# Quantising the next chunk's input on GpSimd in the last phase of a fused attention and feed-forward kernel

## The chip, the cores and the metric

The kernel runs on one core of one Trainium2 chip. The metric is the device time of one execution in microseconds (us). The core has four engines that matter here: TensorE (PE in the profile), VectorE (DVE), ScalarE (ACT) and GpSimd (POOL). Each has its own instruction stream, works it off in order, and is held by semaphores.

## The reference, cut to what matters

Four blocks follow each other on x of 64 x 64 rows of 128 numbers: an attention over a context, a mixture of SwiGLU experts, a gated sum of eight ReLU experts, and a feed-forward block with quantised inputs. Each is `x = x + block(layernorm(x), ...)`. The change is in the fourth block:

```python
def _act_quant(x):
    scale = 127.0 / jnp.clip(jnp.max(jnp.abs(x), axis=-1, keepdims=True), 1e-05)
    return jnp.clip(jnp.round(x * scale), -128.0, 127.0) / scale
gate = jax.nn.silu(bitlinear(x, w_gate))       # bitlinear quantises x, and has w in {-1, 0, 1} * mean
up = bitlinear(x, w_up)                        # w_gate, w_up: 512 x 128
return bitlinear(gate * up, w_down)            # w_down: 128 x 512
```

## The kernel before

The 4096 rows of x stay in SBUF as 32 tiles of 128 rows. They are worked off in 8 chunks (`CHUNKS`) of 4 tiles (`CT`). Phase 4 is the fourth block. Its engines share one order of stages, written out in `Dense.run` and `Dense.body`; each engine takes from it the stages that it has work in. Chunk 0 is quantised while phase 3 ends. `run` then does chunk 0's products and, straight behind them, quantises chunk 1. Then `body(c)` is called for c = 1 to 8; the calls for 2 to 5 are a loop on the engines. `body(c)` works on several chunks at once:

- `up` (4 tiles, chunk c): PE makes the gate and up products into two rings of two banks each. ACT makes `sg` = Silu of the gate product times a factor `dgu` (L1801, two buffers). DVE multiplies it with the up product and the other factor (L1843) into `pr`, which lies in the old `pin_n`.
- Input of chunk c + 1: DVE finds the largest magnitude (`quant`: `Quant.largest`, L1374), turns it into the bound `a1` (L1376) and its inverse `r1` (L1378). ACT rounds four times 128x128 into `xr` (`rounded`, L1383). PE turns `xr` (`xT`, L1755), ACT copies it to `xqT` (L1794), and the next body's products read that. `scales` (L1388, DVE) makes `dgu` from `a1`.
- `largest` (chunk c, DVE): the largest magnitude of `pr` (L1848, 128x2048), the bound `a2` (L1850) and its inverse `r2` (L1852). `requant` (DVE) rounds `pr` into `qr`, four instructions (L1857).
- Chunk c - 1: PE turns `qr` (`turn`, L1768), ACT copies to `qT` (L1805), PE makes the down product (`down`, L1775). `factor` (DVE, L1861) makes `dd` from `a2`, before `largest` writes `a2` again.
- Chunk c - 2: ACT scales the down product into `y` (L1812, four instructions), GpSimd adds it to X (`add`, L1824), and SP stores X.
- `norm` (GpSimd, chunk c + 2): a power of -0.5 on 128x4 numbers (L156), subtract the mean (L157), multiply (L159). It waits for `xr` of the chunk before it.

The order of the stages in a body is

```python
for stage, j in (("up", 0), ("up", 1), ("up", 2), ("up", 3), ("turn", 0), ("turn", 1), ("down", 0), ("turn", 2), ...):
    ...   # after up 1: "quant" c + 1 and "add" c - 2; after up 3: "rounded" c + 1; after turn 1: "xT" c + 1
if downs:   do("factor", 0, c - 1)
if more:    do("scales", 0, c + 1)
if ups:     do("largest", 0, c)
if further: do("norm", 0, c + 2)
if ups:     do("requant", 0, c)
```

`adds` holds from body 2 on, `more` up to body 6, `further` up to body 5, `ups` up to body 7.

Of the kernel before, what the change touches and what calls it, by code (L numbers as in the profile page):

```python
# [25 lines left out]
P = 128  # L26
TILES = B * S // P
CT = 4
# [73 lines left out]
def kernel_program(nc, x, ctx_in, itok, Wq, Wk, Wv, Wo, bo, Wg, rbias, W1, W2, W3, Ws1, Ws2, Ws3,  # L102
                   p_in, p_out, w_gate, w_up, w_down, out, phases=4):
    top = ExitStack()
    with top:
# [1251 lines left out]
        class Quant:  # L1357


            def __init__(self, st):  # L1360
                self.xn, self.dev = sb(st, "xn4", [P, CT, D]), sb(st, "dev4", [P, CT, 1])
                self.xr = sb(st, "xr4", [P, CT, D])
                self.a1, self.r1, self.dgu = sb(st, "a1", [P, CT]), sb(st, "r1", [P, CT]), sb(st, "dgu", [P, 2, CT])
                self.s_xn, self.s_norm, self.s_r1, self.s_xr, self.s_dgu = (
                    sem(st, n) for n in ("s4_xn", "s4_norm", "s4_r1", "s4_xr", "s4_dgu"))

            def norm(self, pool, c):
                if not (isinstance(c, int) and c == 0):
                    pool.wait_ge(self.s_xr, c)
                normalise(pool, self.s_norm, self.dev, self.xn, c, self.s_xn)  # L1370

            def largest(self, dve, me, c):
# [4 lines left out]
                me.wait()  # L1377
                dve.reciprocal(self.r1[:, :], self.a1[:, :]).then_inc(self.s_r1, 1)  # L1378

            def rounded(self, act, c):  # L1380
                act.wait_ge(self.s_r1, c + 1)
                for j in range(CT):
                    ins = act.activation(self.xr[:, j, :], self.xn[:, j, :], ACT.Copy, bias=ROUND, scale=self.r1[:, j:j + 1])  # L1383
                ins.then_inc(self.s_xr, 1)

            def scales(self, dve):
                wide = [P, 2, CT]
                dve.tensor_tensor(self.dgu[:, :, :], self.a1[:, :].rearrange("p (a t) -> p a t", a=1).to_broadcast(wide),  # L1388
                                  mean_w[:, 0:2].rearrange("p (a t) -> p a t", t=1).to_broadcast(wide), ALU.mult).then_inc(self.s_dgu, 1)


# [280 lines left out]
        class Dense:  # L1672
# [107 lines left out]
            def on_scalar(self, act):  # L1780
                act.sem_inc(self.G.free, 2)
                act.sem_inc(self.T.free, 2)
                act.sem_inc(self.XT.free, 1)
                act.sem_inc(self.XT.full, 1)

                def do(stage, j, c):
                    n = c * CT + j
                    if stage == "rounded":
                        self.wait_positive(act, self.XT.full, c)
                        quant.rounded(act, c)  # L1790
                    elif stage == "xT":
                        self.wait_positive(act, self.U.full, c * CT)
                        self.XT.wait_full(act, c)
                        act.activation(self.xqT[:, :, :].rearrange("p t d -> p (t d)"), self.XT.bank(0)[:, :], ACT.Copy,  # L1794
                                       bias=-ROUND).then_inc(self.XT.free, 1)
                    elif stage == "up":
                        if j == 0:
                            act.wait_ge(quant.s_dgu, c + 1)
                        self.U.wait_free(act, n)
                        self.G.wait_full(act, n)  # L1800
                        act.activation(self.sg[:, j % 2, :], self.G.bank(j)[:, :], ACT.Silu, scale=quant.dgu[:, 0, j:j + 1]).then_inc(self.G.free, 1)  # L1801
                    elif stage == "turn":
                        act.wait_ge(self.s_down, n + 1)
                        self.T.wait_full(act, n)
                        act.activation(self.qT[:, j, :], self.T.bank(j)[:, :], ACT.Copy, bias=-ROUND).then_inc(self.T.free, 1)  # L1805
                    elif stage == "add":
                        act.wait_ge(self.s_down, n + 2 * CT)
                        act.wait_ge(self.s_dd, c + 1)
                        act.sem_inc(self.s_turn, 1)
                        self.wait_positive(act, self.s_added, c)  # L1810
                        for q in range(CT):
                            ins = act.activation(self.y[:, q, :], bank[6][:, q * D:(q + 1) * D], ACT.Copy, scale=self.dd[:, q:q + 1])  # L1812
                        ins.then_inc(self.s_scaled, 1)
                return do

            def on_gpsimd(self, pool):
                def do(stage, j, c):
                    rows4 = bass.ds(c * CT, CT)
                    if stage == "norm":
                        quant.norm(pool, c)  # L1820
                    elif stage == "add":
                        pool.wait_ge(self.s_scaled, c + 1)
                        pool.sem_inc(self.s_begun, 1)
                        pool.tensor_tensor(X[:, rows4, :], X[:, rows4, :], self.y[:, :, :], ALU.add).then_inc(self.s_added, 1)  # L1824
                return do

            def on_vector(self, dve, me):
# [3 lines left out]
                def do(stage, j, c):  # L1831
                    n = c * CT + j
                    if stage == "quant":
                        quant.largest(dve, me, c)
                    elif stage == "scales":
                        self.wait_positive(dve, self.U.free, c * CT + (0 if isinstance(c, int) and c == 0 else 2))
                        quant.scales(dve)
                        dve.wait_ge(quant.s_dgu, c + 1)
                    elif stage == "up":
                        self.G.wait_read(dve, n)  # L1840
                        self.U.wait_full(dve, n)
# [2 lines left out]
                                                 ALU.mult, ALU.mult).then_inc(self.U.free, 1)  # L1844
                    elif stage == "largest":
                        self.U.wait_read(dve, n + CT - 1)
                        self.wait_positive(dve, self.s_dd, c)
                        me.done(dve.tensor_reduce(self.a2[:, :], self.pr[:, :, :], AX.X, ALU.max, apply_absolute_value=True))  # L1848
                        me.wait()
                        me.done(dve.tensor_scalar(self.a2[:, :], self.a2[:, :], 1e-5, 1.0 / 127.0, ALU.max, ALU.mult))  # L1850
                        me.wait()
                        me.done(dve.reciprocal(self.r2[:, :], self.a2[:, :]))  # L1852
                        me.wait()
                    elif stage == "requant":
                        self.wait_positive(dve, self.T.full, n)
                        for q in range(CT):
                            dve.tensor_scalar(self.qr[:, q, :], self.pr[:, q, :], self.r2[:, q:q + 1], ROUND,  # L1857
                                              ALU.mult, ALU.add).then_inc(self.s_qr, 1)
                    elif stage == "factor":
                        self.wait_positive(dve, self.s_scaled, c)  # L1860
                        dve.tensor_scalar(self.dd[:, :], self.a2[:, :], mean_w[:, 2:3], None, ALU.mult).then_inc(self.s_dd, 1)  # L1861
                return do

        if phases >= 3:
# [45 lines left out]
```

## Time and profile before

| | |
|---|---|
| median of 3 runs | 1111.03 us (1110.08 to 1111.75) |
| profiled execution, its own time | 1109.14 us |
| its span in the profile | 1107.4 us |
| phase 4 in it, from the first gate product to the end | 1023.3 to 1107.4 us |
| DVE busy over the span | 840.7 us (76%) |
| POOL busy over the span | 595.2 us (54%) |

The profile shows one execution on the slowest core. Busy time is the time in which an engine executes something; idle time of an engine that nothing waits for costs nothing. The time of the profiled execution lies 1.7 us above its span and 1.9 us below the median.

### The profile page before, as it was taken

The numbers are of one execution on the slowest core, as the hardware profiler recorded it, in microseconds if no ns is written. First come the engines' busy times: TensorE is split into PE (matmuls) and PEld (weight loads), VectorE is DVE, ScalarE is ACT, GpSimd is POOL, SyncE is SP. The second block draws the span as 40 slices with busy tenths as digits, with TensorE's granted clock in tenths as the row PEclk, the third lists the DMA queues.
The fourth block names the chain that finished last, engine by engine and source line by source line (L and its number), as shares of the span: only waits on it lengthen the run. The fifth ranks groups of instructions, "written<-read, shape, count | busy, mean of one in ns | idle before, by whom it ended". The sixth has DMA issues, their size and how long they took to land. (4 is left out here: it accounts for less than half of the span.)

```text
span 1107.4 us, 20703 instructions
## 1 busy us (share of the span) xinstructions
PE 1024.4 (93%) x6287; PEld 808.3 (73%) x6287; DVE 840.7 (76%) x1768; ACT 579.3 (52%) x1081; POOL 595.2 (54%) x526
## 2 busy tenths in 40 slices
PE   6799999999998799999999999999979999999665
PEld 4677777777776687877878787878858888887333
DVE  4887667667666566777676867777769999999996
ACT  4244235235233465655555656565545555555686
POOL 6153253253240156565656565655639999998542
PEclk9999999999999899999999999999989999999899
DMA  8700000000000123222222222223100000000001
GB/s 207 203 23 20 6 14 19 5 14 19 6 5 1 67 81 102 72 90 68 87 74 84 70 84 68 95 58 105 49 1 0 2 0 0 0 0 1 11 28 39
DMA packets 72438, 51.89 MB, mean 47 GB/s; under 512 B 38420, under 2 KB 57110, under 8 KB 72390
## 3 DMA queue, kind: packets, MB, share of 16 engines
q1 hardware_dynamic: 72310, 51.04, 15.8%
q8 instruction: 24, 0.39, 0.2%
q10 hardware_dynamic: 80, 0.26, 0.1%
q14 instruction: 24, 0.20, 0.1%
HBM read 49.04 MB, written 2.24 MB: 46 GB/s over the span
## 5 line engine op out<-in xcount | busy, mean ns | idle before, releaser
L1136 POOL TENSOR_TENSOR act<-act,WB 128x512 f32<-128x512 f32 (+1 forms) x176 | 227.2, 1293 | 182.9 <-ACT act L1098 182.8
L1169 DVE TENSOR_TENSOR HL<-bank,HH 128x512 fp32r<-128x512 f32 x192 | 132.6, 690 | 104.3 <-ACT HH L1103 100.8
L1103 ACT CAST HH<-bank 128x512 fp32r<-128x512 f32 x192 | 112.6, 586 | 111.8 <-DVE bank L1165 102.8
L794 POOL TENSOR_TENSOR QB<-QH,one 128x512 bf16<-128x512 f32 x60 | 61.1, 1044 | 173.3 <-ACT QH L726 173.2
L1098 ACT ACTIVATE act<-bank 128x512 f32<-128x512 f32 x192 | 115.2, 600 | 60.8 <-PE bank L1039 54.8
L1165 DVE TENSOR_TENSOR bank<-bank,act 128x512 f32<-128x512 f32 x192 | 132.7, 691 | 9.9 <-POOL act L1136 6.8
L1554 ACT ACTIVATE HH<-bank 128x512 fp32r<-128x512 f32 x128 | 76.7, 599 | 80.4 <-PE bank L1496 79.0
L1321 POOL TENSOR_TENSOR masked<-same,chl 128x512 fp32r<-128x512 f32 x64 | 84.1, 1314 | 18.1 <-DVE same L1312 18.1
L1616 DVE SCALAR_TENSOR_TENSOR HL<-bank,HH 128x512 fp32r<-128x512 f32 x128 | 83.3, 679 | 2.3 <-ACT HH L1554 2.1
L649 PE MATMUL bank<-st_v,PT 128*64 128x130 f32 x1024 | 74.0, 281 | 11.8 <-DVE On L870 9.7
L1593 POOL TENSOR_TENSOR acc<-acc,part 128x512 f32<-128x512 f32 x56 | 78.7, 1405 | 6.8 <-DVE part L1624 6.5
L1037 PE MATMUL bank<-XH,W1H 128*128 128x512 f32 x192 | 78.8, 410 | 2.7 <-issue 2.7
L1037 PE MATMUL bank<-XH,W2H 128*128 128x512 f32 x192 | 77.3, 402 | 2.9 <-DVE HL L1169 2.9
L1045 PE MATMUL bank<-HH,W3H 128*128 128x512 f32 x192 | 75.6, 394 | 1.9 <-DVE HL L1169 1.9
L1047 PE MATMUL bank<-HL,W3H 128*128 128x512 f32 x192 | 76.2, 397 | 0.0
L1039 PE MATMUL bank<-XL,W2H 128*128 128x512 f32 x192 | 76.0, 396 | 0.0
L1039 PE MATMUL bank<-XL,W1H 128*128 128x512 f32 x192 | 75.8, 395 | 0.0
L649 PEld LDWEIGHTS bank<-st_v,PT 128*64 128x64 f32 x1024 | 55.5, 136 | 27.8 <-issue 19.3
L1038 PE MATMUL bank<-XH,W2L 128*128 128x512 f32 x192 | 75.8, 395 | 0.0
L1038 PE MATMUL bank<-XH,W1L 128*128 128x512 f32 x192 | 75.7, 394 | 0.0
L1046 PE MATMUL bank<-HH,W3L 128*128 128x512 f32 x192 | 74.8, 389 | 0.0
L815 DVE TENSOR_TENSOR OL<-bank,OH 128x512 fp32r<-128x512 f32 x64 | 43.2, 685 | 37.4 <-ACT OH L713 37.4
(253 smaller groups left out, 2601.5 us busy)
## 6 DMA issues: line engine op xcount, KB each, us to landing
WB<-wmem SPq DMA_DIRECT2D x64, 256.0 KB, 3.1
WB<-wmem SPq DMA_DIRECT2D x32, 170.0 KB
st_t<-in_ctx SPq DMA_DIRECT2D x16, 128.0 KB, 2.6
st_v<-in_ctx SPq DMA_DIRECT2D x64, 32.0 KB, 2.1
nat<-in_L_ffn_W SPq DMA_DIRECT2D x4, 512.0 KB
nat<-in_itok_BxS2xS SPq DMA_DIRECT2D x16, 128.0 KB, 3.6
nat<-in_ctx SPq DMA_DIRECT2D x16, 128.0 KB, 6.3
out<-X SPq DMA_DIRECT2D x8, 256.0 KB, 2.3
```

The costliest lines, as they stand in the source:

```text
L649: ins = pe.matmul(O.bank(k)[b * S:(b + 1) * S, (h - h0) * 130:(h - h0 + 1) * 130], PT[:, h, b * S:(b + 1) * S], st_v[:, j, b, :, :].rearra ...
L1037: pe.matmul(to, hi[:, v, 0:rows(v)], XH[q][:, :], start=True, stop=False)
L1038: pe.matmul(to, lo[:, v, 0:rows(v)], XH[q][:, :], start=False, stop=False)
L1039: pe.matmul(to, hi[:, v, 0:rows(v)], XL[q][:, :], start=False, stop=True).then_inc(U.full, 1)
L1098: act.activation(act1[0:m, v % HD, :], U1.bank(v)[0:m, :], ACT.Silu).then_inc(U1.free, 1)
L1103: act.copy(HH[0:m, v % HD, :], U2.bank(v)[0:m, :]).then_inc(s_hi, 1)
L1136: pool.tensor_tensor(act1[0:m, v % HD, :], act1[0:m, v % HD, :], WB[0:m, s % SLOTS, :], ALU.mult).then_inc(s_gated, 1)
L1165: dve.tensor_tensor(to, to, act1[0:m, v % HD, :], ALU.mult).then_inc(s_hid, 1)
L1169: dve.tensor_tensor(HL[0:m, v % HD, :], U2.bank(v)[0:m, :], raw(HH[0:m, v % HD, :]), ALU.subtract).then_inc(U2.free, 1)
L1321: pool.tensor_tensor(self.masked[:, e % 4, :], self.same[:, e % 2, :], raw(self.chl[:, q, :]), ALU.mult).then_inc(self.s_mask, 1)
L1593: pool.tensor_tensor(acc[:, q, :], acc[:, q, :], part[:, v % 2, :], ALU.add).then_inc(s_added, 1)
L1616: dve.scalar_tensor_tensor(HL[:, v % HD, :], U[v % 4][:, :], 0.0, raw(HH[:, v % HD, :]), ALU.max, ALU.subtract).then_inc(s_lo, 1)
```

## The change

For chunks 1 to 7 the bound, the inverse, the rounding and `dgu` of the next chunk's input, and `dd` for chunks 0 to 7, are made by GpSimd. The inverse becomes a power of -1 (a constant `less`, set once in phase 3 by a memset). DVE keeps the reduction of the input, which now writes a tensor of its own, `top`. ACT rounds chunk 0 only. The stages keep their places in the common order: GpSimd's stream in a body is `add`, `rounded`, `factor`, `scales`, `norm`. DVE's `largest` still waits for `s_dd`, which GpSimd now raises.

```diff
+            def peak(self, dve, c):
+                dve.wait_ge(self.s_xn, c + 1)
+                if not (isinstance(c, int) and c < 2):
+                    dve.wait_ge(self.s_bound, 2 * c - 2)
+                dve.tensor_reduce(self.top[:, :], self.xn[:, :, :], AX.X, ALU.max, apply_absolute_value=True).then_inc(self.s_peak, 1)
+
+            def bounds(self, pool, c):
+                pool.wait_ge(self.s_peak, c)
+                pool.wait_ge(self.s_dgu, c)
+                pool.sem_inc(self.s_pause, 1)
+                pool.tensor_scalar(self.a1[:, :], self.top[:, :], 1e-5, 1.0 / 127.0, ALU.max, ALU.mult).then_inc(self.s_bound, 1)
+                pool.wait_ge(self.s_bound, 2 * c - 1)
+                pool.tensor_tensor(self.r1[:, :], self.a1[:, :], self.less[:, :].to_broadcast([P, CT]), ALU.pow).then_inc(self.s_bound, 1)
+                pool.wait_ge(self.s_bound, 2 * c)
+                pool.sem_inc(self.s_pause, 1)
+                for j in range(CT):
+                    ins = pool.tensor_scalar(self.xr[:, j, :], self.xn[:, j, :], self.r1[:, j:j + 1], ROUND, ALU.mult, ALU.add)
+                ins.then_inc(self.s_xr, 1)
...
             def norm(self, pool, c):
                 if not (isinstance(c, int) and c == 0):
                     pool.wait_ge(self.s_xr, c)
+                else:
+                    pool.memset(self.less[:, :], -1.0).then_inc(self.s_less, 1)
+                    pool.wait_ge(self.s_less, 1)
...
# ScalarE
-                    if stage == "rounded":
-                        self.wait_positive(act, self.XT.full, c)
-                        quant.rounded(act, c)
-                    elif stage == "xT":
+                    if stage == "xT":
...
# GpSimd
+                    elif stage == "rounded":
+                        pool.wait_ge(self.XT.full, c)
+                        quant.bounds(pool, c)
+                    elif stage == "scales":
+                        pool.wait_ge(self.U.free, c * CT + 2)
+                        quant.scales(pool)
+                    elif stage == "factor":
+                        self.wait_positive(pool, self.s_scaled, c)
+                        pool.wait_ge(self.s_qr, n + 1)
+                        pool.sem_inc(quant.s_pause, 1)
+                        pool.tensor_scalar(self.dd[:, :], self.a2[:, :], mean_w[:, 2:3], None, ALU.mult).then_inc(self.s_dd, 1)
...
# VectorE
                     if stage == "quant":
-                        quant.largest(dve, me, c)
-                    elif stage == "scales":
-                        self.wait_positive(dve, self.U.free, c * CT + (0 if isinstance(c, int) and c == 0 else 2))
-                        quant.scales(dve)
-                        dve.wait_ge(quant.s_dgu, c + 1)
+                        quant.peak(dve, c)
...
                     elif stage == "largest":
                         self.U.wait_read(dve, n + CT - 1)
+                        me.wait()
                         self.wait_positive(dve, self.s_dd, c)
...
-                    elif stage == "factor":
-                        self.wait_positive(dve, self.s_scaled, c)
-                        dve.tensor_scalar(self.dd[:, :], self.a2[:, :], mean_w[:, 2:3], None, ALU.mult).then_inc(self.s_dd, 1)
```

## Rows read from the trace of the kernel before

**Rows 1.** The page, part 1: busy us (share) xinstructions.

```profile
PE 1024.4 (93%) x6287; PEld 808.3 (73%) x6287; DVE 840.7 (76%) x1768; ACT 579.3 (52%) x1081; POOL 595.2 (54%) x526
```

**Rows 2.** Windows: us, PE, PEld, DVE, ACT, POOL busy, PEclk, DMA.

```profile
1031.00:1040.00 9.00, 5.93 (x19) 2.96 (x20) 7.77 (x25) 5.31 (x12) 3.13 (x3) 0.50 0.00 1
...
1067.48:1076.71 9.23, 6.13 (x44) 3.67 (x44) 8.92 (x17) 7.53 (x18) 4.35 (x4) 1.00 0.10 28
```

**Rows 3.** Timeline of VectorE, one steady body: start us, us, what.

```profile
1065.42 0.68 DVE L1374 TENSOR_REDUCE a<-xn 128x4 f32<-128x512 f32 x1
1066.13 0.39 DVE L1376 TENSOR_SCALAR a<-a 128x4 f32<-128x4 f32 x1
...
1066.81 1.41 DVE L1843 SCALAR_TENSOR_TENSOR pin_n<-bank,dgu,sg 128x512 f32<-128x512 f32 x2
...
1068.27 0.16 DVE L1388 TENSOR_TENSOR dgu<-a,mean_w 128x8 f32<-128x8 f32 x1
1068.49 2.29 DVE L1848 TENSOR_REDUCE a<-pin_n 128x4 f32<-128x2048 f32 x1
1070.81 0.69 DVE L1850 TENSOR_SCALAR a<-a 128x4 f32<-128x4 f32 x1
...
1071.75 1.67 DVE L1857 TENSOR_SCALAR pout_n<-pin_n,r 128x512 f32<-128x512 f32 x4
1073.33 1.40 DVE L1843 SCALAR_TENSOR_TENSOR pin_n<-bank,dgu,sg 128x512 f32<-128x512 f32 x2
1074.65 0.68 DVE L1374 TENSOR_REDUCE a<-xn 128x4 f32<-128x512 f32 x1
```

**Rows 4.** Timeline of GpSimd, the same body.

```profile
1068.32 1.02 POOL L156 TENSOR_TENSOR dev<-MV,half 128x4 f32<-128x4 f32 x1 [1.82 <-ACT xr L1383]
1069.31 1.04 POOL L157 TENSOR_TENSOR xn<-X,MV 128x512 f32 x1
1070.43 1.04 POOL L159 TENSOR_TENSOR xn<-xn,dev 128x512 f32<-128x512 f32 x1
1074.46 1.27 POOL L1824 TENSOR_TENSOR X<-X,y 128x512 f32 x1 [2.98 <-ACT y L1812]
```

**Rows 5.** Timeline of ScalarE, the same body.

```profile
1066.77 1.28 ACT L1383 ACTIVATE xr<-xn,r 128x128 f32<-128x128 f32 x4 [0.48 <-DVE r L1378]
...
1071.88 1.27 ACT L1801 ACTIVATE sg<-bank,dgu 128x512 f32<-128x512 f32 x2 [1.09 <-PE bank L1762]
1073.03 1.14 ACT L1812 ACTIVATE y<-bank,dd 128x128 f32<-128x128 f32 x4
```

**Rows 6.** GpSimd's groups by line and form: count | busy us, mean ns.

```profile
L782 POOL TENSOR_TENSOR X<-X,bo_bc 128x128 f32 x24 | 10.2, 458 | 1.1 <-POOL xn L159 1.1
...
L1253 POOL TENSOR_SCALAR nat<-wup_n,scalew 128x512 f32<-128x512 f32 x1 | 0.7, 693 | 0.8 <-DVE nat L1261 0.8
...
L179 POOL MEMSET wtok<- 128x4 f32 x1 | 0.1, 104 | 0.0
```

**Rows 7.** Timeline of phase 3, GpSimd and VectorE at once.

```profile
910.01 1.16 POOL L156 TENSOR_TENSOR dev<-MV,half 128x4 f32<-128x4 f32 x1
...
910.73 0.41 DVE L1312 TENSOR_SCALAR same<-nat 128x512 f32 x1
```

**Rows 8.** Timelines of VectorE and ScalarE, run's quantising of chunk 1 and the last bodies.

```profile
1030.79 0.69 DVE L1374 TENSOR_REDUCE a<-xn 128x4 f32<-128x512 f32 x1
...
1038.13 0.67 DVE L1374 TENSOR_REDUCE a<-xn 128x4 f32<-128x512 f32 x1
...
1083.89 0.68 DVE L1374 TENSOR_REDUCE a<-xn 128x4 f32<-128x512 f32 x1
...
1090.92 1.41 DVE L1843 SCALAR_TENSOR_TENSOR pin_n<-bank,dgu,sg 128x512 f32<-128x512 f32 x2
...
1094.44 2.29 DVE L1848 TENSOR_REDUCE a<-pin_n 128x4 f32<-128x2048 f32 x1
...
1031.98 1.28 ACT L1383 ACTIVATE xr<-xn,r 128x128 f32<-128x128 f32 x4 [5.22 <-DVE r L1378]
```

More of the change, by code:

```diff
@@ L1363, in __init__ @@
                 self.a1, self.r1, self.dgu = sb(st, "a1", [P, CT]), sb(st, "r1", [P, CT]), sb(st, "dgu", [P, 2, CT])
-                self.s_xn, self.s_norm, self.s_r1, self.s_xr, self.s_dgu = (
-                    sem(st, n) for n in ("s4_xn", "s4_norm", "s4_r1", "s4_xr", "s4_dgu"))
+                self.top, self.less = sb(st, "top4", [P, CT]), sb(st, "less_one", [P, 1])
+                self.s_xn, self.s_norm, self.s_r1, self.s_xr, self.s_dgu, self.s_peak, self.s_bound, self.s_less, self.s_pause = (
+                    sem(st, n) for n in ("s4_xn", "s4_norm", "s4_r1", "s4_xr", "s4_dgu", "s4_peak", "s4_bound", "s4_less", "s4_pause"))
             def norm(self, pool, c):
@@ L1384, in rounded, with scales @@
                 ins.then_inc(self.s_xr, 1)
-            def scales(self, dve):
+            def scales(self, eng):
                 wide = [P, 2, CT]
-                dve.tensor_tensor(self.dgu[:, :, :], self.a1[:, :].rearrange("p (a t) -> p a t", a=1).to_broadcast(wide),
+                eng.tensor_tensor(self.dgu[:, :, :], self.a1[:, :].rearrange("p (a t) -> p a t", a=1).to_broadcast(wide),
                                   mean_w[:, 0:2].rearrange("p (a t) -> p a t", t=1).to_broadcast(wide), ALU.mult).then_inc(self.s_dgu, 1)
@@ L1817, in do @@
                 def do(stage, j, c):
-                    rows4 = bass.ds(c * CT, CT)
+                    n, rows4 = c * CT + j, bass.ds(c * CT, CT)
                     if stage == "norm":
                         quant.norm(pool, c)
+                    elif stage == "rounded":
[9 more added lines that the diff above has]
+                        pool.tensor_scalar(self.dd[:, :], self.a2[:, :], mean_w[:, 2:3], None, ALU.mult).then_inc(self.s_dd, 1)
                     elif stage == "add":
```

## The prediction

> **What bounds the kernel now.** I read the page's busy shares first [rows 1]: over the span TensorE is the busiest and VectorE is at 76%. But the change touches only phase 4, so the windows of that phase come next. From about 1049 us the bodies repeat every 9.23 us, and in one such stretch VectorE is busy 8.92 us, ScalarE 7.53, TensorE 6.13 and GpSimd 4.35 [rows 2]. VectorE's timeline shows what a body is there [rows 3]. Call T the start of its short reduction (1065.42). It goes from one instruction to the next without waiting for anyone until the next T (1074.65). So VectorE sets the pace in phase 4, and whatever leaves its stream shortens the body, if nothing new has to be waited for. From body 1 to body 6, T moves from 1038.13 to 1083.89 [rows 8]: 45.76 us for five periods, 9.15 each.
>
> One more thing is to be seen there. The bound of 128x4 at 1070.81 takes 0.69 us and ends at 1071.50. GpSimd's multiply runs until 1070.43 + 1.04 = 1071.47 [rows 3, 4]. VectorE's tensor_scalar from SBUF to SBUF waited until the GpSimd instruction was through. I call this a hold.
>
> **What leaves VectorE.** After the short reduction (busy until T + 0.68) the bound and the inverse stood in front of up 2, which began at T + 1.39. Without them up 2 can begin at about T + 0.60: instructions overlap by 0.08 (up 0 and 1 are 1.40, and the reduction begins 1.32 after up 0). That is 0.79 us. Up 3 ended at 1068.22, dd and dgu followed, and the long reduction began at 1068.49, 0.27 later. With 0.06 for the wait on its own semaphore, 0.21 are saved. Together 1.0 us a body: the long reduction could start at T + 2.08 (before: T + 3.07).
>
> **What it now waits for.** That reduction overwrites a2, so it waits for s_dd. dd is made by `factor`, and on GpSimd `factor` stands behind `rounded`, which is the whole of bound, power and four roundings. This is the step that decides. Its chain from T:
> - Reduction done, T + 0.68. GpSimd wakes: with a semaphore increment in between, as here, it took 0.29 from the end of y (1073.03 + 1.14) to the add at 1074.46 [rows 4, 5]; I take 0.27. T + 0.95.
> - Bound, 128x4. GpSimd's two-input forms are 0.458 us for 128x128 and 1.27 for 128x512 [rows 4, 6], which makes 2.1 ns an element and 0.19 fixed. I take 0.19; the memset of 128x4 (0.10) is the low end, 0.46 the high one. Then a wait on itself: 1069.31 + 1.04 to 1070.43 is 0.08.
> - Power, 128x4: 1.02 us, the same operation as L156. Then a wait with an increment, 0.27.
> - Four roundings, 128x128. The one tensor_scalar with a column of scales is 0.693 for 128x512 [rows 6]. With 0.19 fixed, 128 elements are 0.19 + 0.13 = 0.31 (rounded), and one starts 0.28 after the other: 1.15. The low end is one instruction of 128x512, 0.69; the high end four of 0.458 less their overlap, 1.74. I take 1.15, since it has the form of the low row.
> - xr is done at T + 3.66, 2.71 after GpSimd began. factor: + 0.16, T + 3.82.
>
> The Trainium skill (GPSIMD Engine Reference, section "Elementwise — side-by-side cycle accounting") speaks against the change. It puts VectorE at about one cycle an element and GpSimd at 1.8 in the best case. An estimate by that page is 0.19 us for 128 elements on top of the fixed part, four roundings of about 1.4, and a sum 2 us above mine. The row, 0.693 for 512 elements where the page gives 0.77, is faster than the page.
>
> The long reduction starts at T + 3.88, 0.81 later than before and 1.80 after VectorE was ready.
>
> **The first loop, through VectorE.** The reduction ends at T + 6.17. Behind factor, GpSimd does dgu (until T + 3.98) and norm at once: power from 3.95, subtraction from 4.94, multiply from 6.06 to 7.10, by the spacing of rows 4. VectorE's bound wants to run at 6.20 and is held until 7.13. From its end to the requantising 0.25, then 1.58 to up 0 and 1.32 to the next T [rows 3]. Period 10.28. Without the hold it would be 9.5.
>
> **The second loop, without VectorE.** From the end of xr (1068.05) to the first sg (1071.88) it takes 3.83, through TensorE's and ScalarE's fixed order. From there to the end of y is 2.29, and 0.29 + 1.27 more is the add [rows 4, 5]. On GpSimd the add stands in front of the next bound. 2.71 + 3.83 + 2.29 + 1.56 - 0.03 = 10.36. Before, this loop was shorter and rested on nothing. So even if the hold is missed, the period doesn't fall to 9.5. I take 10.3: five periods 51.5 against 45.76, **+5.75**.
>
> **The ends.** Run, chunk 1: the reduction ends at 1031.48, GpSimd begins at 1031.75 and needs 2.71. At that time VectorE's four requantisings run, and I add 0.15 twice for holds: the power in rows 7 took 1.16 where 1.02 is usual, beside a VectorE tensor_scalar. xr is done at 1034.76 in place of 1033.26 [rows 8], and VectorE's up 0 hangs on it: **+1.5**. Body 6 has no norm behind it, so no hold: bound at 6.20, done 6.37, requantising 6.62, up 0 of body 7 at T + 8.20, before 7.03 [rows 8]: +1.2. In body 7 GpSimd makes dd in time, and in front of the long reduction at 1094.44 the same 0.2 is saved as above: -0.2. Together **+1.0**.
>
> **Edits at no cost.** ScalarE loses 1.28 us a body, but what follows waits for TensorE's turn of xr, so nothing is won. dgu is ready at T + 3.98, its reader at about T + 7.5; xn at T + 7.10, its reader at the next T. Were GpSimd later by 3 us, these would be waited for. The memset and wait in phase 3 cost GpSimd 0.2 us, where TensorE sets the pace. dd of chunk 7 comes behind the add of chunk 6, still 2 us before y. SP's stores follow the adds, with nothing behind them. The three waits on GpSimd have factor, dgu, norm and the next add queued behind them; VectorE and ScalarE wait for those, as counted.
>
> **Does the power hold VectorE?** In phase 3 a VectorE tensor_scalar of 0.41 ran from 910.73 to 911.14, inside the power's span of 910.01 to 911.17 [rows 7]. So it doesn't, and the requantisings in run can go on beside it. The Trainium skill (SBUF — State Buffer, section "Terms") says otherwise: the port pair that both engines use is held for the full instruction, and the other engine fully blocks. By it the sum would be that of rival D.
>
> **The sum.** 5.75 + 1.5 + 1.0 = 8.25 us on the profiled execution's 1109.14 (span 1107.4 and 1.7 around it), 1117.4. The median lies 1.9 higher; I carry that over: 1111.03 + 8.25 = **1119.3 us**. The chain through GpSimd counts seven times (run, five periods, body 6), so each 0.1 us in it is 0.7 us in the end.
>
> **The rivals.**
> - A, cheap GpSimd. Roundings 0.69 (0.46 less) and both wakes 0.08 (0.38 less): the chain is about 0.85 shorter. 8.25 - 7 x 0.85 = +2.3, **1113.3**. For it speaks the form of the row, against it the fixed part of every instruction. 0.12.
> - B, dear GpSimd. Roundings 1.74: +0.59 x 7 = +4.1, **1123.4**. For it speaks that it is GpSimd's only repeated 128x128 row [rows 6]; against it, that the row has two inputs. 0.13.
> - C, the clock. Around run's quantising, where TensorE waits long, the granted clock is 0.50 (1.2 GHz), against 1.00 in the steady bodies [rows 2]. Here its wait for xr grows by 1.0 us a body (T + 3.66 for T + 2.63). If the clock fell to the lower level, the TensorE part of the 3.83, about 1.5 us, would double, and the second loop with it: 5 x 1.5 = +7.5, **1126.8**. 0.06.
> - D, the power holds VectorE after all. Then three requantisings in run fall among the four roundings and each delays one by 0.4: +1.2, **1120.5**. Rows 7 speak against it. 0.08.
> - E, faster. The wait for s_dd vanishes: it would if the chain took 1.74 less, which is 0.97 from bound to roundings. 8.25 - 12.2 = -3.9, **1107.1**. It decides from a chain shortened by 1.5 on (under 0.2% it starts to be seen). The power alone is 1.02, so this needs the power of -1 to be cheaper than that of -0.5. 0.04. Between A and E, with the chain about 1.2 shorter, lies no change: 0.06.
>
> **How the numbers follow.** Forecast 0.51, A 0.12, B 0.13, C 0.06, D 0.08, E 0.04, no change 0.06. The range takes A and B, and a little over for small instructions dearer than 0.19: 1113.0 to 1124.5; outside lie C, E and no change, 0.16. A change under 0.2% (2.2 us) can't be told from none here: faster 0.04; within 0.2% 0.07, as A ends close to the bound; slower 0.89.
>
> **What would show it.** In the new trace VectorE stands idle about 1.8 us in front of the long reduction in bodies 1 to 6, released by GpSimd's dd. VectorE's bound behind it takes 0.9 us in bodies 1 to 5, and ends with GpSimd's multiply. The period is 10.3, GpSimd's roundings have about 0.28 us from start to start, and the add ends about where the bound begins. up 0 of body 1 begins 1.5 us later. It is wrong if the roundings are off 0.3 us, or if the wait in front of the long reduction is missing.

## The result: slower by more than forecast

The changed kernel takes **1129.29 us** (median of 4 runs, 1124.22 to 1131.17) where the kernel before takes 1111.39 (4 runs): ratio **1.0152**, 95% interval 1.0125 to 1.018. The forecast was 1119.3 with a range to 1124.5. The direction was right, and the time lies above the range. The profiled execution took 1129.67 us, with a span of 1127.8.

In the new code the short reduction is L1388 (it writes `top`). GpSimd's bound is L1394, its power L1396, its roundings L1400, `factor` L1851 and the add L1855. VectorE's long reduction is L1876.

Now the same body as in [rows 3 to 5]. First the timeline of VectorE in the changed kernel (start us, us, what, and in brackets the idle time before and who ended it):

```profile
1065.27 0.68 DVE L1388 TENSOR_REDUCE top<-xn 128x4 f32<-128x512 f32 x1
1066.05 1.41 DVE L1870 SCALAR_TENSOR_TENSOR pin_n<-bank,dgu,sg 128x512 f32<-128x512 f32 x2
1070.40 2.29 DVE L1876 TENSOR_REDUCE a<-pin_n 128x4 f32<-128x2048 f32 x1 [2.94 <-POOL dd L1851]
1072.72 0.86 DVE L1878 TENSOR_SCALAR a<-a 128x4 f32<-128x4 f32 x1
...
1073.83 1.67 DVE L1885 TENSOR_SCALAR pout_n<-pin_n,r 128x512 f32<-128x512 f32 x4
1076.23 1.41 DVE L1870 SCALAR_TENSOR_TENSOR pin_n<-bank,dgu,sg 128x512 f32<-128x512 f32 x2 [0.73 <-ACT sg L1821]
1077.56 0.67 DVE L1388 TENSOR_REDUCE top<-xn 128x4 f32<-128x512 f32 x1
```

The stream that ran through before now stands for 2.94 us in front of the long reduction, released by GpSimd's dd (forecast: 1.8), and once more for 0.73. The bound behind it takes 0.86 and ends (1073.58) with GpSimd's multiply (1072.52 + 1.04). The timeline of GpSimd in the same body:

```profile
1065.64 1.28 POOL L1855 TENSOR_TENSOR X<-X,y 128x512 f32 x1 [4.78 <-ACT y L1832]
1067.01 0.24 POOL L1394 TENSOR_SCALAR a<-top 128x4 f32<-128x4 f32 x1
1067.34 1.03 POOL L1396 TENSOR_TENSOR r<-a,less_one 128x4 f32<-128x4 f32 x1
1068.58 1.41 POOL L1400 TENSOR_SCALAR xr<-xn,r 128x128 f32<-128x128 f32 x4 [0.21 <-POOL r L1396]
1069.96 0.31 POOL L1851 TENSOR_SCALAR dd<-a,mean_w 128x4 f32<-128x4 f32 x1
...
1072.52 1.04 POOL L159 TENSOR_TENSOR xn<-xn,dev 128x512 f32<-128x512 f32 x1
1077.92 1.28 POOL L1855 TENSOR_TENSOR X<-X,y 128x512 f32 x1 [4.37 <-ACT y L1832]
```

Here the four roundings take 1.41 us, and from the bound's start to the end of xr it is 2.98, where 1.15 and 2.71 were forecast. The bound starts at T + 1.74 and not at T + 0.95, since the add in front of it ends only then. The largest difference from the forecast comes behind xr. TensorE's and ScalarE's timelines in the changed kernel:

```profile
1070.04 1.11 PE L1778 MATMUL bank<-ident,xr 128*128 128x128 f32 x4 [3.35 <-POOL xr L1400]
...
1075.34 1.27 ACT L1821 ACTIVATE sg<-bank,dgu 128x512 f32<-128x512 f32 x2 [1.13 <-PE bank L1785]
1076.49 1.15 ACT L1832 ACTIVATE y<-bank,dd 128x128 f32<-128x128 f32 x4
```

From the end of xr (1069.99) to the first sg it is now 5.35 us, where [rows 5] have 3.83 for the same work. The windows say why (us, PE, PEld, DVE, ACT, POOL busy, PEclk, DMA), in the changed kernel:

```profile
1041.00:1095.00 54.00, 33.53 (x192) 22.58 (x192) 36.81 (x53) 27.37 (x56) 33.55 (x57) 0.82 0.07 20
1070.00:1075.30 5.30, 4.54 (x31) 3.82 (x32) 4.79 (x7) 1.79 (x3) 3.48 (x5) 0.70 0.00 0
```

and the same two in the kernel before, the second one from the end of its xr to its sg:

```profile
1041.00:1095.00 54.00, 36.95 (x277) 22.69 (x276) 51.83 (x93) 44.60 (x101) 22.76 (x21) 1.00 0.09 26
1068.05:1071.90 3.85, 3.29 (x31) 2.41 (x32) 3.68 (x7) 2.66 (x6) 3.07 (x3) 1.00 0.13 39
```

The same 31 matmuls ran at a granted clock of 1.00 (2.4 GHz) before and of 0.70 after, so for a part of the stretch at 1.2 GHz. Over the 54 us, which are some four and a half of its bodies, the clock is 0.82. The waits of this phase in the changed kernel (waiter, releaser, us, count, longest):

```profile
DVE a L1876 <- POOL dd L1851: 17.0, 6, 3.0
PE bank L1778 <- POOL xr L1400: 27.0, 7, 8.0
```

T, the start of the short reduction, moves from 1041.57 (body 1) to 1101.13 (body 6): 59.56 us for five periods, 11.91 each. Before, it was 45.76 [rows 8].

### The profile page after: what moved, and what is told of

The parts are those of the page before. It is cut to its first block and busy times, and to the rows that moved or that the text cites. A ratio compares the mean times of both kernels' runs of the same rounds, so it can differ in the third digit from the quotient of the medians.

```text
span 1127.8 us, 20741 instructions
## 1 busy us (share of the span) xinstructions
PE 1034.3 (92%) x6287; PEld 817.8 (73%) x6287; DVE 837.5 (74%) x1739; ACT 570.6 (51%) x1053; POOL 617.0 (55%) x584
```

## The experiments

The ratios are against the kernel before, with 95% intervals. "Clock" is the granted clock over 1041 to 1095 us of each profiled execution. The ends of this stretch fall at another place of the bodies in each run, and body 1 of the kernel before is at 0.86 by itself, so that a few hundredths there say little. The period is the mean of the five from T of body 1 to T of body 6. The text below goes by bodies in the middle, which take 9.23 us in the kernel before.

| run | median us | ratio | period us | clock |
|---|---|---|---|---|
| before | 1111.39 | | 9.15 | 1.00 |
| after | 1129.29 | 1.0152 [1.0125, 1.018] | 11.91 | 0.82 |
| e1: after, TensorE fed | 1120.94 | 1.0107 [1.009, 1.0124] | 10.77 | 0.96 |
| e2: before, TensorE fed | 1111.83 | 1.0007 [0.9994, 1.002] | 9.38 | 0.96 |
| e3: after, add last | 1124.89 | 1.0143 [1.0126, 1.016] | 11.29 | 0.91 |
| e4: after, rounding on ScalarE | 1119.04 | 1.0083 [1.0062, 1.0104] | 10.51 | 0.97 |
| e5: after, dd early | 1126.81 | 1.0155 [1.0132, 1.0178] | 11.74 | 0.85 |
| e6: e3 and e5 | 1123.16 | 1.0113 [1.0096, 1.0129] | 10.84 | 0.92 |
| e7: e6, TensorE fed | 1120.71 | 1.0094 [1.0075, 1.0112] | 10.52 | 0.97 |
| e8: before, only factors moved | 1110.44 | 0.9995 [0.9984, 1.0005] | 9.18 | 0.99 |
| e8b: e8, norm first | 1112.31 | 1.0009 [0.9995, 1.0023] | 9.19 | 1.00 |
| e9: before, xn a place per chunk | 1115.42 | 1.0038 [1.0022, 1.0054] | 9.87 | 0.91 |
| e10: e9 and e8b | 1117.16 | 1.0048 [1.0032, 1.0064] | 10.00 | 0.88 |
| e11: before, add behind bound 1 | 1109.9 | 0.9991 [0.998, 1.0003] | 9.01 | 0.99 |
| e12: before, memset ahead of the add | 1113.53 | 1.0012 [1.0, 1.0025] | 9.44 | 1.00 |

### e1 and e2: is it TensorE's clock?

While TensorE waits for xr, it makes constant products into a bank that is free by then and that the turn of xr overwrites. The kernel's output doesn't change. e1 does so in the changed kernel, e2 (4 products, 16 for chunk 1) in the kernel before.

```diff
                     if stage == "xT":
-                        pe.wait_ge(quant.s_xr, c + 1)
                         self.XT.wait_free(pe, c)
+                        for q in range(24 if isinstance(c, int) and c == 1 else 10):
+                            pe.matmul(self.XT.bank(0)[:, :], WQ[2][:, 0, :], ...
+                                      start=True, stop=True)
+                        pe.wait_ge(quant.s_xr, c + 1)
```

> The changed kernel, and in front of its wait for xr TensorE makes 10 more products of 128x512 from constants into the bank that the turn of xr then overwrites (24 of them for chunk 1). Nothing of the result changes. Theory 1 (the changed kernel loses in two parts: loops made longer by GpSimd's chain, and TensorE's clock, which falls in the 3.3 us gap in front of xr): the granted clock stays at 0.95 or more in the bodies, the 5.3 us from the end of xr to sg go back to about 3.9, the period falls from 11.9 to 10.8 us, and the time from 1129.3 to 1121 to 1123 us. Rival (the clock is a companion, and the length comes from contention for SBUF or from slow semaphores): the clock rises, the period stays at 11.7 to 12, time 1128 to 1131 us.

> Control: the kernel before with the same products in front of its wait for xr (4 in a body, 16 for chunk 1). Its clock was at 1.00 in the steady bodies already, so theory 1 expects no change: 1111.4 within 2 us, with some tenths won behind run's quantising, where the clock was 0.50. Rival (feeding TensorE helps or harms by itself): a difference of over 3 us.

e1 takes 1120.94 us against 1129.29. Its windows, over the same 54 us and from the end of xr to the first sg:

```profile
1041.00:1095.00 54.00, 43.08 (x278) 25.48 (x277) 41.43 (x62) 33.01 (x67) 37.10 (x59) 0.96 0.07 20
1065.30:1069.20 3.90, 3.31 (x31) 2.47 (x32) 3.40 (x4) 1.82 (x4) 3.48 (x5) 1.00 0.00 0
```

The 31 matmuls are back at a clock of 1.00 and at 3.90 us. VectorE in e1:

```profile
1061.22 0.68 DVE L1388 TENSOR_REDUCE top<-xn 128x4 f32<-128x512 f32 x1
...
1065.69 2.29 DVE L1879 TENSOR_REDUCE a<-pin_n 128x4 f32<-128x2048 f32 x1 [2.48 <-POOL dd L1854]
...
1072.03 0.68 DVE L1388 TENSOR_REDUCE top<-xn 128x4 f32<-128x512 f32 x1
```

and GpSimd in e1:

```profile
1060.93 1.28 POOL L1858 TENSOR_TENSOR X<-X,y 128x512 f32 x1 [2.89 <-ACT y L1835]
1062.30 0.24 POOL L1394 TENSOR_SCALAR a<-top 128x4 f32<-128x4 f32 x1
...
1063.87 1.41 POOL L1400 TENSOR_SCALAR xr<-xn,r 128x128 f32<-128x128 f32 x4 [0.21 <-POOL r L1396]
...
1071.75 1.28 POOL L1858 TENSOR_TENSOR X<-X,y 128x512 f32 x1 [2.90 <-ACT y L1835]
```

The wait for dd stays, 2.48 us, and the bodies take 10.8 us. Add to add, the loop is 1.28 (add) + 0.09 + 2.98 (bound to xr) + 3.89 (xr to sg at 1069.17) + 2.58 (sg to the next add) = 10.82. In the changed kernel the same sum is 1.28 + 0.09 + 2.98 + 5.35 + 2.58 = 12.28, the distance of its adds. Only one term differs, and it is the one with the clock in it. It differs in every body. From the end of xr to the first sg it is, in us:

| body | 1 | 2 | 3 | 4 | 5 | 6 | sum |
|---|---|---|---|---|---|---|---|
| before | 3.58 | 3.83 | 3.83 | 3.83 | 3.63 | 3.52 | 22.2 |
| after | 4.92 | 5.77 | 5.35 | 4.79 | 5.09 | 4.44 | 30.4 |
| e1 | 3.86 | 3.89 | 3.89 | 3.88 | 4.33 | 3.53 | 23.4 |

The control e2 changes nothing that can be measured, so the feeding by itself is neither a gain nor a cost there.

### e4: a shorter wait for xr

GpSimd keeps bound and power (the inverse) and makes both factors, and only the rounding goes back to ScalarE:

```diff
-                pool.wait_ge(self.s_bound, 2 * c)
-                pool.sem_inc(self.s_pause, 1)
-                for j in range(CT):
-                    ins = pool.tensor_scalar(self.xr[:, j, :], self.xn[:, j, :], self.r1[:, j:j + 1], ROUND, ...)
-                ins.then_inc(self.s_xr, 1)
...
+                    act.wait_ge(self.s_bound, 2 * c)
```

> The changed kernel with the rounding given back to ScalarE; bound and power stay on GpSimd, dd stands behind the power. The chain from GpSimd's start to xr becomes 0.25 + 0.09 + 1.03 + 0.07 + 1.28 = 2.72 us instead of 2.98, and VectorE's wait for dd falls from 2.9 to about 1 us. If the chain to xr sets the period: 0.27 x 7 = 1.9 us less, and some clock with it, 1124 to 1127 us. If VectorE's wait for dd sets it: 6 x 1.4 = 8 us and more, under 1121 us.

1119.04 us, which is what I had put down for the case that VectorE's wait for dd sets the period (under 1121). e5, below, speaks against that reading. What came about is the other case with far more of the clock won back than I had allowed: TensorE's wait for xr is 2.85 us in place of 3.35, the clock is 0.84 in body 1 and 1.00 in bodies 2 to 5 without any feeding, and the last three of these take 10.37 us. Add to add that is 1.25 (to the bound) + 2.68 (bound to xr) + 3.86 + 2.59 = 10.38, the loop of e1 with a shorter chain. VectorE waits 1.22 for dd, since `factor` needn't wait for the roundings. Bound, power and factors on GpSimd still cost 0.8%. It isn't the length of this one pause that decides, though. The turns of xr show in their length the clock that they meet, 0.66 at 2.4 GHz and up to 1.11 below it; in the changed kernel four of them are

```profile
1057.34 1.11 PE L1778 MATMUL bank<-ident,xr 128*128 128x128 f32 x4 [3.37 <-POOL xr L1400]
...
1082.34 0.66 PE L1778 MATMUL bank<-ident,xr 128*128 128x128 f32 x4 [3.36 <-POOL xr L1400]
1094.06 1.11 PE L1778 MATMUL bank<-ident,xr 128*128 128x128 f32 x4 [3.35 <-POOL xr L1400]
```

(the one of 1070.04 stands above) and in e3, below, two are

```profile
1064.43 0.66 PE L1781 MATMUL bank<-ident,xr 128*128 128x128 f32 x4 [2.44 <-POOL xr L1400]
1075.79 1.11 PE L1781 MATMUL bank<-ident,xr 128*128 128x128 f32 x4 [2.44 <-POOL xr L1400]
```

The same pause is followed by either level. A turn of 0.66 doesn't say that the level holds behind it: after the one of 1082.34 the first sg still comes 4.79 us behind xr. In the changed kernel all bodies lose clock (0.73 to 0.86), in e3 with its pauses of 2.44 us body 1 and those that begin at 1060.54 and 1071.88 (0.84 and 0.85), and in e4 with 2.85 only body 1. What the clock costs is to be read as a mean over bodies.

### e3, e5, e6, e7: the order on GpSimd

e3 moves the add behind norm. e5 gives dd a place per chunk and makes it first in the body, so that the long reduction needn't wait for `rounded`. e6 is both, and e7 is e6 with the feeding of e1.

```diff
+                if downs:
+                    do("early", 0, c - 1)
...
+                if adds:
+                    do("late", 0, c - 2)
...
-                    elif stage == "factor":
-                        self.wait_positive(pool, self.s_scaled, c)
+                    elif stage == "early":
...
-                    elif stage == "add":
+                    elif stage == "late":
```

> The changed kernel with GpSimd's add of y moved from in front of bound, power and rounding to behind norm. If the second loop (xr, sg, y, add, bound) binds: the bound follows the short reduction by 0.27 us instead of waiting for the add, the first loop takes over, the period falls from 11.9 to about 11.2, time 1125 us. If the loop through VectorE binds, or TensorE's clock alone: no change, 1129 us.

> The changed kernel with dd in a place of its own for each chunk, made by GpSimd first in the body, so that VectorE's long reduction doesn't wait for it any more. Theory 1 (GpSimd's chain to xr and from there through TensorE, ScalarE and the add sets the period; VectorE's 2.9 us of waiting only fill the time): the wait moves to another place of VectorE's stream, period 11.7 to 12, time 1128 to 1130 us. Rival, my prediction's deciding step (the wait for dd sets the period): 6 x 2.9 = 17 us less, or down to the next bound, 1112 to 1120 us.

> The changed kernel with both edits at once: dd in a place of its own and first in the body, the add behind norm. Neither loop is left. What remains is the chain short reduction, GpSimd, xr, turn, ScalarE, sg, up 0 and 1: 0.95 + 2.98 + 3.83 + 0.7 + 1.32 = 9.8 us a body at the full clock, about 11 at the clock seen in the changed kernel. Theory 1: 1121 to 1124 us, VectorE waits for sg. Rival (VectorE's 1 us of saved instructions comes out once nothing waits for dd): under 1112 us.

> The same with TensorE fed in front of xr (10 products, 24 for chunk 1), so that the clock stays. Theory 1: period 9.8 to 10.1 us, time 1114.5 to 1117 us, still slower than before, since the chain through GpSimd is longer than a body of the kernel before. If only loops and clock were to blame: 1110 us or less.

e3 comes to the expected 1125 us. The bound starts at T + 0.86, and what sets the pace now is the first loop, through VectorE's wait for dd:

```profile
1064.79 2.29 DVE L1879 TENSOR_REDUCE a<-pin_n 128x4 f32<-128x2048 f32 x1 [2.27 <-POOL dd L1854]
...
1068.22 2.42 DVE L1888 TENSOR_SCALAR pout_n<-pin_n,r 128x512 f32<-128x512 f32 x4
```

Its bodies take 11.34 to 11.44 us, whether their clock is 1.00 or 0.85. So in e3 the clock isn't what costs. The requantisings are held beside the add that has moved there, 2.42 us in place of 1.67; without that the first loop would be some 10.6, close below the second.

e5 takes the wait for dd away altogether, and the time doesn't come back (1.0155). The wait has moved in VectorE's stream, as e5's timeline shows:

```profile
1065.46 2.29 DVE L1879 TENSOR_REDUCE a<-pin_n 128x4 f32<-128x2048 f32 x1
1067.79 0.20 DVE L1881 TENSOR_SCALAR a<-a 128x4 f32<-128x4 f32 x1
...
1071.75 1.68 DVE L1888 TENSOR_SCALAR pout_n<-pin_n,r 128x512 f32<-128x512 f32 x4 [3.55 <-PE bank L1794]
```

The requantising overwrites `qr`, so it waits until TensorE has turned the last tile of it, and two of these turns stand behind that of xr in TensorE's order. Both waits are one delay, that of xr, seen at two places. e6, where the add is out of the loop as well, brings bodies of 10.7 us. Its VectorE:

```profile
1065.79 2.29 DVE L1882 TENSOR_REDUCE a<-pin_n 128x4 f32<-128x2048 f32 x1
...
1069.57 3.47 DVE L1891 TENSOR_SCALAR pout_n<-pin_n,r 128x512 f32<-128x512 f32 x4 [1.08 <-PE bank L1797]
```

and its GpSimd:

```profile
1069.79 1.16 POOL L159 TENSOR_TENSOR xn<-xn,dev 128x512 f32<-128x512 f32 x1
1070.91 1.45 POOL L1861 TENSOR_TENSOR X<-X,y 128x512 f32 x1
```

The four requantisings take 3.47 us in place of 1.67: they are tensor_scalars from SBUF to SBUF, and they lie beside GpSimd's multiply and add. They stand in the loop that is left: 3.84 (T to the end of xr) + 2.16 (to the last turn of `qr`) + 3.39 (to up 0) + 1.32 = 10.71. It isn't the clock: bodies 3 to 5 of e6 have 1.00. So e6 met its expected 1121 to 1124 us (1123.16) for another reason than the one given, which had 9.8 us a body at full clock. e7 is the same with 0.99 or 1.00 from body 2 on, and its bodies are still 10.7. That it would come to under 1117 us was wrong (1120.71); the holds don't vanish, they fall on whatever tensor_scalar stands there.

### e8, e8b: only the factors moved, and what sets the pace before

In the kernel before only dgu and dd go to GpSimd. Bound, inverse and rounding of the input stay. e8b puts norm in front of dgu.

```diff
+                    elif stage == "scales":
+                        pool.wait_ge(self.U.free, c * CT + 2)
+                        pool.wait_ge(quant.s_r1, c + 1)
+                        quant.scales(pool)
+                    elif stage == "factor":
+                        self.wait_positive(pool, self.s_scaled, c)
...
-                        dve.tensor_scalar(self.dd[:, :], self.a2[:, :], mean_w[:, 2:3], None, ALU.mult).then_inc(self.s_dd, 1)
```

> The kernel before, and only dgu and dd of each chunk made by GpSimd; reduction, bound, inverse stay on VectorE, the rounding on ScalarE. The two small instructions leave VectorE, and nothing stands behind a longer chain: dd is ready about 0.5 us behind the add, 1.4 us ahead of its reader. 0.21 us in each of seven bodies: 1.5 us less, 1108.5 us against 1110.0 in the same chip's runs (ratio 0.9985). Rival (any small instruction more on GpSimd holds VectorE's bound or rounding): 0 to +2 us.

> dgu and dd on GpSimd as in the experiment with the two factors only, but dgu behind norm, so that norm begins when xr is done, 0.5 us earlier than there. If that experiment gave its 0.2 us a body back because norm came later and held the requantising: VectorE's bound is held again until the multiply is through, the requantising isn't, and the time is 0 to 1.5 us under that of the kernel before. Rival: no difference from that experiment (ratio 0.9995).

Nothing can be measured (0.9995 and 1.0009), though two instructions have left VectorE's stream. The 1.5 us hoped for in e8 lie at the edge of its interval. VectorE in e8:

```profile
1058.66 0.60 DVE L1378 TENSOR_SCALAR a<-a 128x4 f32<-128x4 f32 x1
...
1060.99 2.29 DVE L1856 TENSOR_REDUCE a<-pin_n 128x4 f32<-128x2048 f32 x1
1063.31 0.17 DVE L1858 TENSOR_SCALAR a<-a 128x4 f32<-128x4 f32 x1
...
1063.73 2.26 DVE L1865 TENSOR_SCALAR pout_n<-pin_n,r 128x512 f32<-128x512 f32 x4
```

The second bound is free now (0.17), but the requantisings behind it are held instead (2.26), and the first bound takes 0.60 in place of 0.39. In e8b the hold is back at the second bound (0.96), the requantisings are free (1.68), and the time is no better. This says that VectorE's stream, unbroken as it looks, wasn't all that set the pace.

### e9, e10: the normalised input in a place of its own

In the kernel before, `xn` gets a place per chunk, so that norm needn't wait for xr; e10 moves the factors too.

```diff
-                self.xn, self.dev = sb(st, "xn4", [P, CT, D]), sb(st, "dev4", [P, CT, 1])
+                self.xn = nat[:, TILES * BPT * S:2 * TILES * BPT * S].rearrange("p (t d) -> p t d", d=D)
...
-                    pool.wait_ge(self.s_xr, c)
+                    pool.wait_ge(self.s_xn, c)
```

> The kernel before; the normalised input lies in a place of its own for each chunk (in memory that phase 3 has done with), so that GpSimd's norm doesn't wait for the rounding and runs right behind the add. If holds cost what the rows say (0.5 us a body at VectorE's second bound, while GpSimd's multiply ends): the multiply ends before the long reduction does, the second bound takes 0.17, and 0.5 x 6 = 3 us go, less what dd and dgu now wait for GpSimd's subtraction (0 to 0.5 a body). Time 0 to 3 us less. Rival (a hold is only a name for time that is lost anyway): no change within 1 us.

> The same, and dgu and dd made by GpSimd, in the order add, dd, norm, dgu, bound, inverse and rounding as before. Nothing of VectorE's stream meets a GpSimd instruction that reads SBUF but its first bound. VectorE's body: 9.23 - 0.5 - 0.2 = 8.5 us, the chain from xr to sg (3.83 us) fits with 0.1 us to spare. Theory: 0.7 x 6 = 4 us less, ratio 0.996. Rival (the chain behind xr is the next bound): 2 us less or nothing.

Both are slower, 0.38% and 0.48%, where 0 to 3 us less were expected of e9 and 4 of e10. The second bound is free as expected (0.17), but the first one is now held for 0.95 us by the add. The five periods are 8.41, 11.04, 9.44, 11.00 and 9.44 us in e9, and 8.72, 10.60, 10.91, 9.40 and 10.35 in e10. Two of them in e9 (the clock is the last but two of the numbers):

```profile
1061.57:1071.01 9.44, 6.09 (x45) 3.68 (x44) 9.12 (x18) 7.42 (x19) 4.30 (x4) 1.00 0.09 28
1071.01:1082.01 11.00, 7.55 (x45) 5.26 (x44) 9.18 (x17) 7.45 (x19) 4.31 (x4) 0.84 0.08 24
```

At full clock a body is 9.44, 0.2 above the 9.23 before, and where the clock falls it is 11.0. So of the 3.6 us that the five periods of e9 are longer, some 3 belong to the two bodies with the lower clock, and the hold leaves about 0.2 a body. e10 has three bodies with 0.84. This is read from the traces and no run takes the two apart.

### e11, e12: does the add set the pace before?

e11 makes GpSimd's add wait until VectorE's first bound and inverse of the body are through. e12 puts a memset of 128x512 in front of the add.

```diff
                     elif stage == "add":
+                        if not (isinstance(c, int) and c + 4 > CHUNKS):
+                            pool.wait_ge(quant.s_r1, c + 4)
                         pool.wait_ge(self.s_scaled, c + 1)
```

```diff
+                        pool.memset(nat[:, 0:512], 0.0)
                         pool.tensor_tensor(X[:, rows4, :], X[:, rows4, :], self.y[:, :, :], ALU.add).then_inc(self.s_added, 1)
```

> The kernel before, and GpSimd's add waits for VectorE's first bound and inverse of the same body (bodies 1 to 6). New theory: the kernel before already runs in the loop xr, sg, y, add, and the bound that the add holds: 0.03 from the add's end to the bound's, 0.25 for the inverse, 1.28 for xr, 3.83 to sg, 2.29 to the end of y, 0.29 + 1.27 for the add, 9.24 us together, its period. So saved VectorE work can't show. With the add behind the bound the loop is open: the bound takes 0.17, norm ends 0.5 us before the long reduction's successor is through, period about 8.65, 3 us less, ratio 0.997. Rival (VectorE's busy time sets 9.23): the hold moves to another instruction, no change within 1 us.

> The kernel before with a memset of 128x512 (about 0.5 us, into memory that nobody reads any more) between y and the add, eight times. GpSimd is idle 2.9 us there in a body. New theory (the add stands in a loop of 9.24 us): the period grows by the whole 0.5, VectorE's first bound takes 0.5 longer, 2.5 to 3.5 us more, ratio 1.0027. Rival, as my prediction had it (before, this loop rested on nothing, VectorE sets the pace): under 1 us more.

In e12 the body grows by 0.36 us, from 9.23 to 9.59, and not by the whole 0.5. First its GpSimd, then its VectorE:

```profile
1067.59 0.53 POOL L1824 MEMSET nat<- 128x512 f32 x1 [2.85 <-ACT y L1812]
1068.08 1.28 POOL L1825 TENSOR_TENSOR X<-X,y 128x512 f32 x1
```

```profile
1068.63 0.75 DVE L1376 TENSOR_SCALAR a<-a 128x4 f32<-128x4 f32 x1
```

The bound takes 0.75 where [rows 3] have 0.39, and it ends (1069.38) with the add (1069.36): 0.36 more, as the body. That is also the whole of the delay: the memset starts 2.45 us behind sg, where the add started 2.58 behind it, and the add follows 0.49 later. The median is 0.12% higher, at the edge of what can be told, and below the 2.5 to 3.5 us expected. In e11 the first bound is free. Its VectorE and then its GpSimd:

```profile
1067.00 0.17 DVE L1376 TENSOR_SCALAR a<-a 128x4 f32<-128x4 f32 x1
...
1071.49 0.66 DVE L1852 TENSOR_SCALAR a<-a 128x4 f32<-128x4 f32 x1
```

```profile
1067.74 1.27 POOL L1826 TENSOR_TENSOR X<-X,y 128x512 f32 x1 [4.63 <-DVE r L1378]
...
1071.08 1.04 POOL L159 TENSOR_TENSOR xn<-xn,dev 128x512 f32<-128x512 f32 x1
```

The period is 9.01, shorter by 0.2 of the 9.23, and the ratio 0.9991 doesn't exclude 1. The 3 us hoped for were not there: the second bound is still held, to the end of norm's multiply (1072.12 against 1072.15). No version here beats the kernel before beyond the uncertainty.

## Why the prediction was wrong

The difference of the two profiled spans is 20.4 us. By stretch, with e1 beside it:

| stretch | forecast | after | e1 |
|---|---|---|---|
| ahead of phase 4's first sg | 0 | +1.9 | +1.0 |
| run, to T of body 1 | +1.5 | +1.5 | +0.65 |
| five periods | +5.75 | +13.8 | +8.1 |
| body 6 to the end | +1.0 | +3.2 | +1.7 |
| sum | +8.25 | +20.4 | +11.5 |

1. **The waits and holds are where they were forecast; the step called deciding didn't decide.** VectorE waits in front of the long reduction for `factor` behind `rounded`, in each of six bodies, 2.94 us (2.48 in e1) for the 1.8 forecast. But e5 takes this wait away and the time stays at 1.0155. The second bound takes 0.86 and ends with norm's multiply. Up 0 of body 1 begins 1.5 us later in its phase (1040.08 against 1036.63, less the 1.9 ahead of it). The power doesn't hold VectorE: in run it goes from 1033.99 to 1035.09 in the changed kernel, and the four requantisings from 1033.33 on take their usual 1.67.
2. **The step that failed: rival C, the clock, at 0.06.** The forecast put TensorE's wait for xr at 1.0 us more a body and left the clock at 1.00. The wait went from 1.2 to 3.35 us, xr to sg from 3.83 to 5.35, and the clock over the 54 us to 0.82. I had taken the 1.00 of the steady bodies for safe, and had not priced that it is lost in part of the bodies. Rival C's mechanism and its size (3.83 grows by 1.5, "5 x 1.5 = +7.5") are what happened, on top of the forecast's own terms: between after and e1 there are 5.7 us in the five periods and 1.4 from body 6 on, 7.1 together, and the way from xr to sg is 7.0 shorter over the six bodies. In run, where the kernel before was at 0.50 already [rows 2], it is 0.85. Over whole executions the size is less well known: by the ratios e1 gives back 5.0 us (0.0045 of 1111), with 1.4 to 8.6 as the interval that the two intervals give, by the medians 8.4. It is the largest term that the sum lacked; with it taken away, e1's 1120.94 lies inside the range. What I should have seen was in the forecast itself: with a period near 10.3 and the same matmuls, TensorE stands idle for 1.1 us a body more, and nothing in the rows says that the clock of 1.00 outlasts that. The Trainium skill (TensorE: Matmul & The Clock Gate, section "A second HAM failure mode: psum-queue depth-cycling") describes a kernel in which pauses between groups of matmuls make the clock go back and forth between its two levels; the 0.70 of the stretch behind xr agrees with that, and so does its return to 1.00 when e1 fills the pause.
3. **A term mis-sized: GpSimd's chain, 2.98 for 2.71.** The four roundings are 1.41, not 1.15: each takes 0.37, and they start 0.35 apart, not 0.28. The bound is 0.24 and dd 0.31, not 0.19 each. Small tensor_scalars on GpSimd have more fixed time than I read from its tensor_tensors. The estimate of 1.4 by the GPSIMD Engine Reference in the Trainium skill, given beside the forecast, came out: 1.41. That is luck in part: 0.37 for 128 elements and 0.69 for 512 [rows 6] give, as an estimate, 0.8 ns an element and 0.27 fixed, where that estimate had 1.5 and 0.19; its two errors cancel. With the 0.09 between the add and the bound, which I had at -0.03, and 0.06 in xr to sg, the second loop is 10.8 at full clock, not 10.3. Five periods in e1 are 8.1 us, 2.3 above the forecast.
4. **The two loops: close together, and the second binds.** I had both at 10.3. In after and e1 it is the second that binds, through the add, xr, TensorE and y. e5 shows it: without the wait for dd the time stays. The first is close below, some 10.6 by e3 less its longer hold, an estimate.
5. **"VectorE sets the pace … whatever leaves its stream shortens the body": wrong as put, though it cost the sum little.** Before, the second loop was already closed, and "rested on nothing" was false. The add of one body before that of [rows 4] is

```profile
1065.22 1.27 POOL L1824 TENSOR_TENSOR X<-X,y 128x512 f32 x1 [2.98 <-ACT y L1812]
```

From there: add 1.27 (to 1066.49), the held bound ends 0.03 later (1066.13 + 0.39), inverse and step to ScalarE 0.25, xr 1.28, xr to sg 3.83, sg to the next add 2.58. That is 9.24, the period. VectorE's stream had no gap because part of it were holds: 0.39 and 0.69 for bounds that take 0.17 when free. Taking the factors out gives nothing (e8), delaying the add by 0.36 costs 0.36 (e12), and freeing the bound gives 0.2 (e11). So stream and loop are both near 9.2, and shortening either one by itself brought nothing that can be measured.

**Open** is why e3's clock is lower than e4's at a shorter pause, why the clock falls in some bodies of e9 and e10 and not in others, and why the changed kernel's profiled execution was 1.9 us late before phase 4. The first sg comes at 1025.78 there, at 1022.5 to 1025.5 in e1, e2, e3 and e5, at 1023.84 before, so I take it for scatter and not for the change.

## What to carry to other kernels

Before work is moved to a slower engine, add up every loop that returns to the same point through other engines, each with the held instructions counted at their ends: two loops of equal length mean that unloading one engine gives nothing and slowing the other costs in full. When a body is made longer while TensorE's work stays the same, its pauses grow, and the clock then belongs in the sum as a likely case: here it was some 8 of the 20 us between the profiled executions. A wait that an early result removes is worth only what the next wait, behind the same late buffer, leaves of it.

## What the runs showed of the hardware

- The length of the pause in front of xr didn't by itself set TensorE's granted clock: 0.82 over the 54 us with 3.35 us, 0.91 with 2.44 (e3), 0.97 with 2.85 (e4), 1.00 with 1.2 (before), and single bodies with the same pause at either level. Ten products into a free bank brought the 3.35 us case to 0.96.
- A VectorE tensor_scalar from SBUF to SBUF beside GpSimd's 128x512 add or multiply ends with it, again and again: 0.17 free, 0.39 to 0.96 held (bounds), 1.67 free, 2.26 to 3.47 held (four requantisings). Move the one, and another is held. In e6 GpSimd's side grew too: multiply 1.16 for 1.04, add 1.45 for 1.28.
- GpSimd's tensor_scalar takes 0.24 to 0.31 us for 128x4, and 0.37 for 128x128 with a column of scales, 0.35 from start to start. The one instruction of 128x512 is 0.69 [rows 6].
